# Top-2 gate of a 64-expert layer: eight-largest operation, exponentials and row sums on ScalarE, bias weights built behind the routing

## The chip, the cores and the metric

The kernel runs on one core of one Trainium2 chip. The metric is the device time of the program in microseconds, the median of several executions. It is one launch that holds a whole four-layer tower; the change touches one stage of it, the feed-forward part of the second layer.

## What is computed

The reference is a small language model tower over 2048 tokens (8 batches of 256) of width 128. The stage that is changed is this one (cut from the reference, names kept):

```python
def _L1_ffn_ref(x, Wg, bg, W1, b1, W2, b2, gamma, beta):
    B, S, D, H, E, K = (2, 256, 128, 512, 64, 2)
    probs = jax.nn.softmax(x @ Wg + bg, axis=-1)
    topk_vals, topk_idx = jax.lax.top_k(probs, K)
    sparse_w = jnp.sum(jax.nn.one_hot(topk_idx, E, dtype=probs.dtype) * topk_vals[..., None], axis=-2)
    h = jax.nn.relu(jnp.einsum('bsd,edh->bseh', x, W1) + b1)
    expert_out = jnp.einsum('bseh,ehd->bsed', h, W2) + b2
    out = jnp.einsum('bse,bsed->bsd', sparse_w, expert_out) + x
    ...
```

Each token gets 64 logits, its two largest probabilities and the two experts they belong to. Only those two experts are evaluated for a token, each weighted by its probability. The stages ahead (embedding, two attentions, a spline feed-forward) and behind (another attention, a recurrent network, a retention layer, a last gated layer) are the same in both kernels.

## The kernel before

Tokens lie on 128 partitions by 16 tiles (`NT` = 16), so a tile of all logits is 128 x 16 x 64 = 128x1024 elements. A stage is a block: every engine has its own program in it, and an all-engine barrier stands between two blocks. The stage `feed_forward1` is four blocks in a row.

1. `gate_top2`. PE makes the logits of the 16 tiles (two PSUM tiles `g_ps`, eight token tiles each). DVE adds the bias, takes the row maximum, subtracts it; ACT takes one exponential of the 128x1024 tile; DVE sums, divides, and then twice finds the largest probability, the first expert that has it (`pick[k]`, a one-hot tile 128x1024, found through index minus 64 where equal, minimum, equal again), and the dense weights `sparse` (one-hot times weight, both k added). POOL in the meantime copies the normalised tokens, the token number and each weight into `rows[k]`, the 132-wide rows to be scattered. SP starts the loads of the first 16 experts' weights (512 KB each).
2. `route`. DVE and PE turn the one-hot picks into a row number for each token and each k, `t.slot[k]`: counts per expert (PE, `rt_count`), overflow blocks, the rank among the tokens of that expert (PE, `rt_rank`), and sums over picks (`pick_sum`: a 128x1024 multiply and a 128x1024 reduction). As soon as `slot[0]` is there, POOL starts to scatter `rows[0]` to the DRAM tensor `tagged_in` with 16 indirect DMAs (`scatter_tagged`). DVE goes on meanwhile with `slot[1]` and with `block_expert`, the table of experts per block of 128 rows.
3. `expert_blocks`. POOL scatters `rows[1]` in 16 more indirect DMAs. PE and ACT turn `sparse` and make the weighted sum of the output biases `b2` with it. SP waits for all 32 scatters (`scattered`), then loads the first blocks of rows (`e_xb`); from then on PE, ACT, DVE, POOL and SP run the 96 expert blocks.
4. A normalisation with the gathered rows.

`Chain` (called `link`) makes DVE wait for its own last instruction before the next one. All instructions of DVE named below run in the order in which they stand in the code. `E` is 64, `X` the innermost axis, `bcast` and `rep` are broadcasts in the access pattern. Where the trace says `f_weight`, `f_pick`, `f_rows`, `rt_tmp`, the buffer numbers are left out.

Of the kernel before, what the change touches and what calls it, by code (L numbers as in the profile page):

```python
# [15 lines left out]
P = 128  # L16
# [673 lines left out]
OVER = 32  # L690


def route(nc, t, name, picks, scatter_first=None, rows=P, pickT=None):

# [2 lines left out]
    with ExitStack() as ctx:  # L699
# [62 lines left out]
        def _(dve):  # L762
# [21 lines left out]
                v.tensor_tensor(allp[:], picks[0][:], picks[1][:], ALU.add).then_inc(merged, 1)  # L784
            link(v.memset(zeros[:], 0.0))
            link(v.tensor_scalar(own[:], t.iota64[:], float(rows), None, ALU.mult))
            pick_sum(0, own, first)
            dve.wait_ge(counted, 1)

            link(v.tensor_scalar(counts[:], pc[:], -1.0, 1.0 / rows, ALU.add, ALU.mult))  # L790
# [741 lines left out]
BLOCKS2 = 96  # L1532
WR = 16
TAGGED = 4


def load_expert(sp, t, w12, w_in, e, u):
# [2 lines left out]
                 t.inp["experts_W12"][bass.ds(e, 1)].rearrange("o p x -> p (o x)")).then_inc(w_in[u], 16)  # L1540


def gate_top2(nc, t, pick, weight, sparse, rows, w12, w_in):

    with ExitStack() as ctx:
        sb = lambda n, s, d=F32: ctx.enter_context(nc.sbuf_tensor("g_" + n, s, d))
        pr, cand, best, tot = sb("pr", [P, NT, E]), sb("cand", [P, NT, E]), sb("best", [P, NT]), sb("tot", [P, NT])
        ps = [ctx.enter_context(nc.psum_tensor(f"g_ps{i}", [P, 8, E], F32)) for i in range(2)]
        scored, shifted, exped, chain_s, numbered, weight_ready = (
            t.sem("g_" + n) for n in ("scored", "shifted", "exped", "chain", "numbered", "weight_ready"))  # L1550
        tag = sb("tag", [P, 2, NT], I32)
        block = ctx.enter_context(nc.Block())

        @block.sync
        def _(sp):
            for u in range(WR):
                load_expert(sp, t, w12, w_in, u, u)

        @block.gpsimd
        def _(pool):  # L1560
            g = nc.gpsimd
            for k in range(2):
                g.iota(tag[:, k], pattern=[[1, NT]], base=k * N, channel_multiplier=NT).then_inc(numbered, 1)
                g.tensor_copy(rows[k][:, :, 0:D], t.xn[:])
                g.memset(rows[k][:, :, SHARE + 1:ROW], 0.0)
            for k in range(2):
                pool.wait_ge(numbered, k + 1)
                g.tensor_copy(rows[k][:, :, TAG].bitcast(I32), tag[:, k])
                pool.wait_ge(weight_ready, k + 1)
                g.tensor_copy(rows[k][:, :, SHARE], weight[k][:]).then_inc(numbered, 1)  # L1570
            pool.wait_ge(numbered, 4)

        @block.tensor
        def _(pe):
            for j in range(NT):
                last = nc.tensor.matmul(ps[j // 8][:, j % 8], t.xT[:, P * j:P * j + P], t.w["g_w"][:], start=True, stop=True)
            last.then_inc(scored, 1)

        @block.scalar
        def _(act):  # L1580
            act.wait_ge(shifted, 1)
            nc.scalar.activation(pr[:], pr[:], ACT.Exp).then_inc(exped, 1)

        @block.vector
        def _(dve):
            link = Chain(dve, chain_s)
            v = nc.vector
            dve.wait_ge(scored, 1)
            for i in range(2):
                link(v.tensor_tensor(pr[:, 8 * i:8 * i + 8], ps[i][:], rep(t.w["g_b"][:], 8), ALU.add))  # L1590
            link(v.tensor_reduce(best[:], pr[:], X, ALU.max))
            v.tensor_tensor(pr[:], pr[:], bcast(best[:], E), ALU.subtract).then_inc(shifted, 1)
            dve.wait_ge(exped, 1)
            link(v.tensor_reduce(tot[:], pr[:], X, ALU.add))
            link(v.reciprocal(tot[:], tot[:]))
            link(v.tensor_tensor(pr[:], pr[:], bcast(tot[:], E), ALU.mult))
            for k in range(2):
                v.tensor_reduce(weight[k][:], pr[:], X, ALU.max).then_inc(weight_ready, 1)
                dve.wait_ge(weight_ready, k + 1)
                link(v.tensor_tensor(cand[:], pr[:], bcast(weight[k][:], E), ALU.is_equal))  # L1600
                link(v.scalar_tensor_tensor(out=cand[:], in0=cand[:], scalar=-float(E), in1=rep(t.iota64[:], NT),
                                            op0=ALU.mult, op1=ALU.add))
                link(v.tensor_reduce(best[:], cand[:], X, ALU.min))
                link(v.tensor_tensor(pick[k][:], cand[:], bcast(best[:], E), ALU.is_equal))
                dst = sparse if k == 0 else cand
                link(v.tensor_tensor(dst[:], pick[k][:], bcast(weight[k][:], E), ALU.mult))
                if k == 0:
                    link(v.scalar_tensor_tensor(out=pr[:], in0=pick[0][:], scalar=-2.0, in1=pr[:], op0=ALU.mult, op1=ALU.add))
            link(v.tensor_tensor(sparse[:], sparse[:], cand[:], ALU.add))


def scatter_tagged(nc, t, rows, k, scattered):
# [204 lines left out]
def feed_forward1(nc, t):  # L1817
    with ExitStack() as ctx:
        sb = lambda n, s, d=F32: ctx.enter_context(nc.sbuf_tensor("f1_" + n, s, d))
        pick, weight = [sb(f"pick{k}", [P, NT, E]) for k in range(2)], [sb(f"weight{k}", [P, NT]) for k in range(2)]  # L1820
        sparse, rows = sb("sparse", [P, NT, E]), [sb(f"rows{k}", [P, NT, ROW]) for k in range(2)]
        out, w12 = sb("out", [P, NT, D]), sb("w12", [P, WR, 2 * HID])
        y = [rows[k][:].rearrange("p j d -> p (j d)")[:, 0:NT * D].rearrange("p (j d) -> p j d", d=D) for k in range(2)]
        w_in = [t.sem(f"f1_w_in{u}") for u in range(WR)]
        y_in = [t.sem(f"f1_y_in{g}") for g in range(4)]
        scattered = t.sem("f1_scattered")
        gate_top2(nc, t, pick, weight, sparse, rows, w12, w_in)

        def scatter_first(pool):
            pool.wait_ge(t.rows_blanked, t.rows_blanked_count)  # L1830
            scatter_tagged(nc, t, rows, 0, scattered)

        route(nc, t, "rt1", pick, scatter_first)
        expert_blocks(nc, t, rows, sparse, out, y, w12, w_in, scattered, y_in)

        def gathered(dve, g):
            o = out[:, 4 * g:4 * g + 4]
            for k in range(2):
                if k == 0:
                    dve.wait_ge(y_in[g], 32)  # L1840
# [925 lines left out]
```

## Time and profile before

| what | us |
|---|---|
| median of 3 runs | 1966.52 (1964.94 to 1967.86) |
| the profiled execution's own time | 1967.43 |
| its span (first to last instruction) | 1965.6 |
| block `gate_top2`, DVE's first to last instruction | 676.14 to 701.57 |
| block `route`, DVE's first instruction to `slot[0]` | 702.09 to 714.58 |
| 32 scatters on POOL, first start to last end | 715.49 to 761.42 |
| first transpose of an expert block on PE | 764.59 |

Over the whole span PE is busy 69%, DVE 57%, POOL 38% and ACT 33% of the time. These shares are means over many blocks with different limits, so they say nothing of the four blocks above; the rows of those blocks do. Times in the rows are from the start of the span. In a row of a timeline the first number is the start, the second the duration, and the bracket at its end the idle time of the engine before it with what ended it.

### The profile page before, as it was taken

What the parts mean: (1) busy time and instruction counts of PE and PEld (TensorE: products, weight loads), DVE (VectorE), ACT (ScalarE), POOL (GpSimd) and SP (SyncE); (2) the same over time, 40 slices, a digit from 0 to 9 for tenths busy, and PEclk for the clock granted to TensorE, in tenths of its full rate; (3) what the DMA queues carried; (4) which work ended last, traced back from release to release, by engine and by line L of the source; (5) the groups of instructions that cost most, each with busy time, mean ns of one, the idle gap of its engine ahead of it and who ended that gap; (6) DMA issues with size and microseconds to landing.
All of it is one profiled execution on the core that took longest, in us unless ns stands there. A gap on an engine that the chain in (4) does not pass through costs nothing. (4 is left out here: it accounts for less than half of the span.)

```text
span 1965.6 us, 60785 instructions
## 1 busy us (share of the span) xinstructions
PE 1348.8 (69%) x22862; PEld 1092.1 (56%) x22870; DVE 1125.3 (57%) x3872; ACT 651.2 (33%) x2380; POOL 748.7 (38%) x1612
## 2 busy tenths in 40 slices
PE   0899624576156315999379968888888888888442
PEld 0566413224134205999346637888888888888232
DVE  4455582695355673777657745555555555554763
ACT  4555321561123202444245622222222222222231
POOL 6333313681400334555435633333333333333211
PEclk9999856898578557999778985555555555555665
DMA  3650004304100313999100000000000000000001
GB/s 65 149 213 1 1 0 129 121 22 121 38 1 0 142 49 99 307 317 324 53 1 1 1 1 1 0 0 0 0 0 0 0 0 0 0 0 0 0 1 43
DMA packets 98709, 108.12 MB, mean 55 GB/s; under 512 B 30637, under 2 KB 76274, under 8 KB 98562
## 3 DMA queue, kind: packets, MB, share of 16 engines
q1 hardware_dynamic: 79298, 91.29, 14.7%
q0 software_dynamic: 6656, 9.55, 1.6%
q10 hardware_dynamic: 12672, 6.29, 1.2%
q8 instruction: 37, 0.61, 0.1%
q14 instruction: 46, 0.38, 0.1%
HBM read 83.74 MB, written 27.53 MB: 57 GB/s over the span
## 5 line engine op out<-in xcount | busy, mean ns | idle before, releaser
L2430 POOL COPY r_states<-gs_h 128x16 f32 x256 | 54.7, 214 | 380.4 <-DVE gs_h L2401 380.4
L2333 PE MATMUL gs_r<-gs_h,r_wh 128*128 128x8 bf16 x2048 | 97.7, 174 | 84.2 <-DVE gs_h L2401 84.2
L2419 POOL TENSOR_TENSOR gs_now<-gs_now 128x48 f32<-128x48 f32 x516 | 137.9, 267 | 20.2
L2361 ACT ACTIVATE gs_r<-gs_r 128x16 f32<-128x16 f32 x256 | 47.1, 184 | 276.7 <-PE gs_r L2333 276.7
L2401 DVE TENSOR_TENSOR_SCAN gs_h<-gs_weigh,gs_feed 128x48 f32<-128x48 f32 x256 | 65.9, 258 | 123.1 <-ACT gs_feed L2366 123.1
L2333 PEld LDWEIGHTS gs_r<-gs_h,r_wh 128*128 128x128 f16 x2048 | 74.8, 105 | 107.4 <-DVE gs_h L2401 107.4
L2394 DVE TENSOR_TENSOR gs_rh<-gs_r,gs_h 128x16 f32<-128x16 f32 x256 | 46.6, 182 | 150.7 <-ACT gs_r L2361 150.7
L1651 POOL DMA_INDIRECT expert_rows<-e_yb,e_xb x96 | 95.6, 996 | 95.6 <-DVE e_yb L1786 94.7
L2333 PE MATMUL gs_c<-gs_rleft,r_wh 128*128 128x8 bf16 x3072 | 118.0, 168 | 0.0
L2333 PE MATMUL gs_r<-gs_hleft,r_wh 128*128 128x8 bf16 x3072 | 118.0, 168 | 0.0
L2333 PE MATMUL gs_z<-gs_hleft,r_wh 128*128 128x8 bf16 x3072 | 117.8, 168 | 0.0
L668 POOL TENSOR_TENSOR a_prob<-a_prob,a_inv 128x512 f32<-128x512 f32 x64 | 66.2, 1041 | 109.1 <-DVE a_inv L631 109.1
L1688 PE MATMUL e_ph<-e_xbT,e_w1c 128*128 128x128 f32 x768 | 103.3, 278 | 0.0
L1697 PE MATMUL e_py<-f_w,e_hid 128*128 128x128 f32 x768 | 102.3, 277 | 0.0
L2333 PEld LDWEIGHTS gs_c<-gs_rleft,r_wh 128*128 128x128 f16 x3072 | 101.7, 104 | 0.0
L2333 PEld LDWEIGHTS gs_r<-gs_hleft,r_wh 128*128 128x128 f16 x3072 | 101.6, 104 | 0.0
L2333 PEld LDWEIGHTS gs_z<-gs_hleft,r_wh 128*128 128x128 f16 x3072 | 101.5, 104 | 0.0
L1778 DVE TENSOR_SCALAR e_hid<-e_ph,w_e_b 128x128 f32<-128x128 f32 x192 | 58.6, 346 | 66.2 <-PE e_ph L1688 65.9
L2333 PE MATMUL gs_c<-gs_rh,r_wh 128*128 128x8 bf16 x2048 | 96.2, 170 | 0.1
L1688 PEld LDWEIGHTS e_ph<-e_xbT,e_w1c 128*128 128x128 f32 x768 | 95.0, 195 | 0.1
L1697 PEld LDWEIGHTS e_py<-f_w,e_hid 128*128 128x128 f32 x768 | 94.3, 193 | 0.1
L1236 DVE COPY_PREDICATED sp_sel<-sp_reached,sp_tab 128x256 f32<-128x256 int32 x240 | 82.7, 431 | 16.7 <-ACT sp_sel L1108 16.7
(549 smaller groups left out, 3695.8 us busy)
## 6 DMA issues: line engine op xcount, KB each, us to landing
f_w<-in_experts_W_dram SPq DMA_DIRECT2D x96, 512.0 KB, 5.1
tagged_in<-blank SPq DMA_DIRECT2D x12, 528.0 KB, 6.8
e_xb<-tagged_in SPq DMA_DIRECT2D x96, 66.0 KB, 4.7
ex_xb<-sorted_in SPq DMA_DIRECT2D x24, 256.0 KB, 5.2
sorted_out<-ex_yb ACTq DMA_DIRECT2D x16, 256.0 KB, 2.9
sorted_in<-zeros SPq DMA_DIRECT2D x6, 512.0 KB, 6.0
sorted_out<-ex_ylate ACTq DMA_DIRECT2D x8, 256.0 KB, 3.2
f_rows<-expert_rows SPq DMA_DIRECT2D x8, 256.0 KB, 5.1
```

The lines of the kernel that those rows point to most:

```text
L668: nc.gpsimd.tensor_tensor(p, p, bcast(inv[:, g % 2, e], S), ALU.mult).then_inc(scaled, 1)
L1236: v.copy_predicated(sel[:, slot], reached[:, slot, 2 * q + c].bitcast(I32).unsqueeze(1).broadcast_to([P, 2, D]), tabs[use % BANKS][:, c]). ...
L1651: nc.gpsimd.indirect_dma_start(out=t.expert_rows, out_offset=bass.IndirectOffsetOnAxis(ap=xb[:, u, TAG:TAG + 1].bitcast(U32), axis=0), in_ ...
L1688: last = nc.tensor.matmul(ph[u % 2][c // 2][:, P * (c % 2):P * (c % 2) + P], w1c[:, u % KEEP, c], xbT[:, u % 2], start=True, stop=True)
L1697: last = nc.tensor.matmul(py[u % 2][:, 0:D], hid[:, u % 2, c], w2[:, u, c], start=c == 0, stop=c == C - 1)
L1778: last = v.tensor_scalar(hid[:, u % 2, c], ph[u % 2][1][:, P * (c - 2):P * (c - 2) + P], t.w["e_b1"][:, bass.ds(e, 1), c], 0.0, ALU.add, A ...
L2333: last = nc.tensor.matmul(bank[g][i][:, m * B:m * B + B], t.wh_parts[wpart][:, g, k, m * P:m * P + P], parts[hpart][:, k * B:k * B + B], s ...
L2361: nc.scalar.activation(r[:, i], bank[R][i][:], ACT.Sigmoid).then_inc(r_ready, 1)
L2394: v.tensor_tensor(rh[:, i], r[:, i], now_h, ALU.mult).then_inc(rp_ready[0], 1)
L2401: v.tensor_tensor_scan(h[:, nxt].rearrange("p w o -> p (w o)"), weigh[:, i].rearrange("p w o -> p (w o)"), feed[:, i].rearrange("p w o -> ...
L2419: g.tensor_tensor(now[k][:, slot].rearrange("p g w -> p (g w)"), full, full.bitcast(BF16)[:, 1:6 * W:2], ALU.subtract).then_inc(np_ready[k ...
L2430: g.tensor_copy(states[:, :, :, bass.ds(n, 1)].rearrange("p k b o -> p (k b o)"), h[:, (u + 1) % RH, :, 2]).then_inc(copied, 1)
```

## The change

Five edits in the one stage.

- The softmax is no longer made over the tile. The eight-largest operation (`v.max`, in the trace `MAX8`) takes the eight largest logits of a token tile, 16 times, on the logits themselves. PE signals after each half of the tiles, and DVE works on the first half while PE makes the second.
- ACT takes exp(second minus first) for all tokens at once (`gap`, 128x16), then for each of the 16 token tiles exp(logit minus largest) with the row sum taken by the accumulator (`tot`). The weights are 1/tot and gap/tot (two 128x16 operations of DVE at the end of the block).
- The search for the picks works on the logits and keeps the index minus 64 in `index[k]`; POOL's copies of the token numbers no longer stand between the copies of the weights.
- In `route`, `first[k]` (64-fold index times rows) is made from `index[k]` by one 128x16 operation each, in place of `pick_sum(k, own, first)`.
- `sparse` is made at the end of `route` (`gate_weights`, three 128x1024 operations), no longer in `gate_top2`.

```diff
-def route(nc, t, name, picks, scatter_first=None, rows=P, pickT=None):
+def route(nc, t, name, picks, scatter_first=None, rows=P, pickT=None, index=None, behind=None):
...
-            pick_sum(0, own, first)
+            if index is None:
+                pick_sum(0, own, first)
+            else:
+                for k in range(K):
+                    link(v.tensor_scalar(first[k][:], index[k][:], float(rows), float(rows * E), ALU.mult, ALU.add))
             dve.wait_ge(counted, 1)
...
             for k in range(1, K):
-                pick_sum(k, own, first)
+                if index is None:
+                    pick_sum(k, own, first)
                 pick_sum(k, base, more)
...
             dve.wait_ge(ids_ready, 1)
+            if behind is not None:
+                behind(link, tmp)
...
             for k in range(2):
                 pool.wait_ge(numbered, k + 1)
                 g.tensor_copy(rows[k][:, :, TAG].bitcast(I32), tag[:, k])
+            for k in range(2):
                 pool.wait_ge(weight_ready, k + 1)
                 g.tensor_copy(rows[k][:, :, SHARE], weight[k][:]).then_inc(numbered, 1)
...
         def _(pe):
             for j in range(NT):
                 last = nc.tensor.matmul(ps[j // 8][:, j % 8], t.xT[:, P * j:P * j + P], t.w["g_w"][:], start=True, stop=True)
-            last.then_inc(scored, 1)
+                if j % 8 == 7:
+                    last.then_inc(scored, 1)
...
         def _(act):
-            act.wait_ge(shifted, 1)
-            nc.scalar.activation(pr[:], pr[:], ACT.Exp).then_inc(exped, 1)
+            act.wait_ge(topped, 1)
+            nc.scalar.activation(gap[:], gap[:], ACT.Exp).then_inc(exped, 1)
+            for j in range(NT):
+                if j >= 2:
+                    act.wait_ge(summed, j - 1)
+                nc.scalar.activation(expd[:, j % 2], lg[:, j], ACT.Exp, bias=negtop[:, j:j + 1],
+                                     accum_out=tot[:, j:j + 1]).then_inc(summed, 1)
...
-            dve.wait_ge(scored, 1)
             for i in range(2):
-                link(v.tensor_tensor(pr[:, 8 * i:8 * i + 8], ps[i][:], rep(t.w["g_b"][:], 8), ALU.add))
-            link(v.tensor_reduce(best[:], pr[:], X, ALU.max))
-            v.tensor_tensor(pr[:], pr[:], bcast(best[:], E), ALU.subtract).then_inc(shifted, 1)
-            dve.wait_ge(exped, 1)
-            link(v.tensor_reduce(tot[:], pr[:], X, ALU.add))
-            link(v.reciprocal(tot[:], tot[:]))
-            link(v.tensor_tensor(pr[:], pr[:], bcast(tot[:], E), ALU.mult))
+                half = slice(8 * i, 8 * i + 8)
+                dve.wait_ge(scored, i + 1)
+                v.tensor_tensor(lg[:, half], ps[i][:], rep(t.w["g_b"][:], 8), ALU.add).then_inc(biased, 1)
+                dve.wait_ge(biased, i + 1)
+                for j in range(8 * i, 8 * i + 8):
+                    last = v.max(top[:, j], lg[:, j])
+                link(last)
+            v.tensor_scalar(negtop[:], top[:, :, 0], -1.0, None, ALU.mult)
+            v.tensor_tensor(gap[:], top[:, :, 1], top[:, :, 0], ALU.subtract).then_inc(topped, 1)
             for k in range(2):
-                v.tensor_reduce(weight[k][:], pr[:], X, ALU.max).then_inc(weight_ready, 1)
-                dve.wait_ge(weight_ready, k + 1)
-                link(v.tensor_tensor(cand[:], pr[:], bcast(weight[k][:], E), ALU.is_equal))
+                link(v.tensor_tensor(cand[:], (lg, rest)[k][:], bcast(top[:, :, k], E), ALU.is_equal))
                 link(v.scalar_tensor_tensor(out=cand[:], in0=cand[:], scalar=-float(E), in1=rep(t.iota64[:], NT),
                                             op0=ALU.mult, op1=ALU.add))
-                link(v.tensor_reduce(best[:], cand[:], X, ALU.min))
-                link(v.tensor_tensor(pick[k][:], cand[:], bcast(best[:], E), ALU.is_equal))
-                dst = sparse if k == 0 else cand
-                link(v.tensor_tensor(dst[:], pick[k][:], bcast(weight[k][:], E), ALU.mult))
+                link(v.tensor_reduce(index[k][:], cand[:], X, ALU.min))
+                link(v.tensor_tensor(pick[k][:], cand[:], bcast(index[k][:], E), ALU.is_equal))
                 if k == 0:
-                    link(v.scalar_tensor_tensor(out=pr[:], in0=pick[0][:], scalar=-2.0, in1=pr[:], op0=ALU.mult, op1=ALU.add))
-            link(v.tensor_tensor(sparse[:], sparse[:], cand[:], ALU.add))
+                    link(v.scalar_tensor_tensor(out=rest[:], in0=pick[0][:], scalar=LOWEST, in1=lg[:], op0=ALU.mult, op1=ALU.add))
+            dve.wait_ge(summed, NT)
+            v.reciprocal(weight[0][:], tot[:]).then_inc(weight_ready, 1)
+            dve.wait_ge(weight_ready, 1)
+            dve.wait_ge(exped, 1)
+            v.tensor_tensor(weight[1][:], gap[:], weight[0][:], ALU.mult).then_inc(weight_ready, 1)
+            dve.wait_ge(weight_ready, 2)
...
+        def gate_weights(link, tmp):
+            link(nc.vector.tensor_tensor(sparse[:], pick[0][:], bcast(weight[0][:], E), ALU.mult))
+            link(nc.vector.tensor_tensor(tmp[:], pick[1][:], bcast(weight[1][:], E), ALU.mult))
+            link(nc.vector.tensor_tensor(sparse[:], sparse[:], tmp[:], ALU.add))
...
-        route(nc, t, "rt1", pick, scatter_first)
+        route(nc, t, "rt1", pick, scatter_first, index=index, behind=gate_weights)
```

On DVE, in the block `gate_top2`, these are the instructions before from the exponential (on ACT, ahead of `g_tot`) to the end of the first pick; the second pick repeats the rows from `f_weight` to `g_cand<-f_pick` without the subtraction, and adds the two products.

```order
L1594 TENSOR_REDUCE g_tot<-g_pr 128x16
L1595 RECIPROCAL g_tot<-g_tot 128x16
L1596 TENSOR_TENSOR g_pr<-g_pr,g_tot 128x1024
L1598 TENSOR_REDUCE f_weight<-g_pr 128x16
L1600 TENSOR_TENSOR g_cand<-g_pr,f_weight 128x1024
L1601 SCALAR_TENSOR_TENSOR g_cand<-g_cand,iota 128x1024
L1603 TENSOR_REDUCE g_best<-g_cand 128x16
L1604 TENSOR_TENSOR f_pick<-g_cand,g_best 128x1024
L1606 TENSOR_TENSOR f_sparse<-f_pick,f_weight 128x1024
L1608 SCALAR_TENSOR_TENSOR g_pr<-f_pick,g_pr 128x1024
```

In the changed kernel DVE has this from the second half of the logits to the end of the first pick, and the two operations that close the block.

```order
L1608 TENSOR_TENSOR g_lg<-g_ps,w_g_b 128x512
L1611 MAX g_top<-g_lg 128x8 x8
L1613 TENSOR_SCALAR g_negtop<-g_top 128x16
L1614 TENSOR_TENSOR g_gap<-g_top 128x16
L1616 TENSOR_TENSOR g_cand<-g_lg,g_top 128x1024
L1617 SCALAR_TENSOR_TENSOR g_cand<-g_cand,iota 128x1024
L1619 TENSOR_REDUCE f_index<-g_cand 128x16
L1620 TENSOR_TENSOR f_pick<-g_cand,f_index 128x1024
L1622 SCALAR_TENSOR_TENSOR g_rest<-f_pick,g_lg 128x1024
...
L1624 RECIPROCAL f_weight<-g_tot 128x16
L1627 TENSOR_TENSOR f_weight<-g_gap,f_weight 128x16
```

The large operations for softmax, for the two maxima and for `sparse` are gone from this block; four per pick and the subtraction remain.

At the end of `route` DVE had, behind the last `slot`, only the making of `block_expert`. It now has these rows; the last three are new there.

```order
L778 CAST slot<-rt_rank 128x16
L814 TENSOR_TENSOR rt_cmp<-rt_ovend,iota 1x2048
L816 TENSOR_REDUCE rt_ids<-rt_cmp 1x32
L817 TENSOR_SCALAR rt_ids<-rt_ids 1x32
L818 COPY rt_ids<-iota 1x64
L819 CAST block_expert<-rt_ids 1x96
L1850 TENSOR_TENSOR f_sparse<-f_pick,f_weight 128x1024
L1851 TENSOR_TENSOR rt_tmp<-f_pick,f_weight 128x1024
L1852 TENSOR_TENSOR f_sparse<-f_sparse,rt_tmp 128x1024
```

The making of `sparse` has moved behind both slots and `block_expert`, into the time in which POOL issues the first 16 scatters.

## Rows read from the trace of the kernel before

**Rows 1.** Timeline of PE, from the logits to the first expert block:
```profile
669.04 7.06 PE L1576 MATMUL g_ps<-w_g_w,xT 128*128 128x64 f32 x32 [1.10 <-PEq L300]
703.37 1.03 PE L727 MATMUL rt_count<-rt_all,ones 128*128 128x64 bf16 x16 [27.27 <-DVE rt_all L784]
...
705.05 3.96 PE L738 MATMUL rt_rank<-rt_all,ones 128*128 128x448 bf16 x22
...
764.59 1.04 PE L1680 MATMUL e_turn<-ident,e_xb 128*128 128x128 f32 x2 [16.78 <-DMA e_xb<-tagged_in]
```

**Rows 2.** Timeline of DVE in the block `gate_top2`:
```profile
676.14 1.42 DVE L1590 TENSOR_TENSOR g_pr<-g_ps,w_g_b 128x512 f32<-128x512 f32 x2 [9.37 <-PE g_ps L1576]
...
681.19 1.22 DVE L1594 TENSOR_REDUCE g_tot<-g_pr 128x16 f32<-128x1024 f32 x1 [1.12 <-ACT g_pr L1582]
682.45 0.25 DVE L1595 RECIPROCAL g_tot<-g_tot 128x16 f32<-128x16 f32 x1
...
685.25 1.22 DVE L1600 TENSOR_TENSOR g_cand<-g_pr,f_weight 128x1024 f32<-128x1024 f32 x1
...
700.35 1.22 DVE L1609 TENSOR_TENSOR f_sparse<-f_sparse,g_cand 128x1024 f32<-128x1024 f32 x1
```

**Rows 3.** Timeline of DVE in the block `route`:
```profile
702.09 1.23 DVE L784 TENSOR_TENSOR rt_all<-f_pick 128x1024 bf16<-128x1024 f32 x1 [0.52 <-PEq L1545]
...
703.65 1.23 DVE L767 TENSOR_TENSOR rt_tmp<-f_pick,rt_own 128x1024 f32<-128x1024 f32 x1
...
706.16 0.22 DVE L790 TENSOR_SCALAR rt_counts<-rt_count 128x64 f32<-128x64 f32 x1
...
711.21 1.28 DVE L772 TENSOR_TENSOR rt_tmp<-f_pick,rt_rank 128x512 f32<-128x512 f32 x2
...
714.41 0.17 DVE L778 CAST slot<-rt_rank 128x16 uint32<-128x16 f32 x1
...
723.28 2.28 DVE L809 TENSOR_TENSOR rt_cmp<-rt_ovend,iota 1x2048 f32<-1x2048 f32 x1
...
728.32 0.20 DVE L814 CAST block_expert<-rt_ids 1x96 int32<-1x96 f32 x1
```

**Rows 4.** Timeline of POOL: the weights' copies, then the scatters:
```profile
685.27 1.27 POOL L1570 COPY f_rows<-f_weight 128x16 f32<-128x16 f32 x1 [11.76 <-DVE f_weight L1598]
686.47 0.21 POOL L1568 COPY f_rows<-g_tag 128x16 int32<-128x16 int32 x1
...
715.49 1.36 POOL L1615 DMA_INDIRECT tagged_in<-f_rows,slot  x1 [20.14 <-DVE slot L778]
717.15 0.98 POOL L1615 DMA_INDIRECT tagged_in<-f_rows,slot  x1 [0.31 <-issue]
...
723.55 2.86 POOL L1615 DMA_INDIRECT tagged_in<-f_rows,slot  x1 [0.30 <-issue]
...
740.91 1.34 POOL L1615 DMA_INDIRECT tagged_in<-f_rows,slot  x1 [2.99 <-POOLq L699]
```

**Rows 5.** Timeline of DVE in the third layer's attention, its eight-largest operations:
```profile
1008.50 0.71 DVE L1980 MAX8 q_top<-q_rs 128x8 f32<-128x16 f32 x8
```

**Rows 6.** Timeline of ACT in the first attention, exponential with row sum:
```profile
62.45 0.47 ACT L589 ACTIVATE a_prob<-a_score,a_low 128x256 f32<-128x256 f32 x1
62.81 0.20 ACT L589 ACTIVATION_READ_ACCUMULATOR a_prob<-a_score,a_low 128x1 f32 x1
```

**Rows 7.** Groups by line and form, ACT's table loads of one attention line:
```profile
L1450 ACT ACT_TABLE_LOAD x4 | 5.1, 1283 | 0.1
```

**Rows 8.** Timeline of DVE and POOL in the first layer's `route`:
```profile
296.18 2.28 DVE L809 TENSOR_TENSOR rt_cmp<-rt_ovend,iota 1x2048 f32<-1x2048 f32 x1
297.01 2.45 POOL L843 DMA_INDIRECT sorted_in<-f_xf,slot  x1 [42.80 <-DVE slot L778]
```

**Rows 9.** Busy time by stretch (last columns: PE clock, DMA share, GB/s):
```profile
692.00:702.00 10.00, 0.00 (x0) 0.00 (x0) 9.33 (x8) 0.00 (x0) 1.27 (x1) 0.50 0.01 2
706.00:709.00 3.00, 3.00 (x21) 1.62 (x18) 2.62 (x12) 0.00 (x0) 0.00 (x0) 0.98 0.00 0
```

More of the change, by code:

```diff
@@ L1534 @@
 TAGGED = 4
+LOWEST = -1e30
 def load_expert(sp, t, w12, w_in, e, u):
@@ L1540, in load_expert, with gate_top2 @@
                  t.inp["experts_W12"][bass.ds(e, 1)].rearrange("o p x -> p (o x)")).then_inc(w_in[u], 16)
-def gate_top2(nc, t, pick, weight, sparse, rows, w12, w_in):
+def gate_top2(nc, t, pick, weight, index, rows, w12, w_in):
     with ExitStack() as ctx:
         sb = lambda n, s, d=F32: ctx.enter_context(nc.sbuf_tensor("g_" + n, s, d))
-        pr, cand, best, tot = sb("pr", [P, NT, E]), sb("cand", [P, NT, E]), sb("best", [P, NT]), sb("tot", [P, NT])
+        lg, rest, cand, expd = sb("lg", [P, NT, E]), sb("rest", [P, NT, E]), sb("cand", [P, NT, E]), sb("expd", [P, 2, E])
+        top, negtop = sb("top", [P, NT, 8]), sb("negtop", [P, NT])
+        gap, tot = sb("gap", [P, NT]), sb("tot", [P, NT])
         ps = [ctx.enter_context(nc.psum_tensor(f"g_ps{i}", [P, 8, E], F32)) for i in range(2)]
-        scored, shifted, exped, chain_s, numbered, weight_ready = (
-            t.sem("g_" + n) for n in ("scored", "shifted", "exped", "chain", "numbered", "weight_ready"))
+        scored, biased, topped, exped, summed, chain_s, numbered, weight_ready = (
+            t.sem("g_" + n) for n in ("scored", "biased", "topped", "exped", "summed", "chain", "numbered", "weight_ready"))
         tag = sb("tag", [P, 2, NT], I32)
@@ L1826, in feed_forward1 @@
         scattered = t.sem("f1_scattered")
-        gate_top2(nc, t, pick, weight, sparse, rows, w12, w_in)
+        index = [sb(f"index{k}", [P, NT]) for k in range(2)]
+        gate_top2(nc, t, pick, weight, index, rows, w12, w_in)
+        def gate_weights(link, tmp):
+            link(nc.vector.tensor_tensor(sparse[:], pick[0][:], bcast(weight[0][:], E), ALU.mult))
+            link(nc.vector.tensor_tensor(tmp[:], pick[1][:], bcast(weight[1][:], E), ALU.mult))
+            link(nc.vector.tensor_tensor(sparse[:], sparse[:], tmp[:], ALU.add))
         def scatter_first(pool):
```

## The prediction, made before the changed kernel was timed

> **What bounds the kernel now.** I read the timeline engine by engine, from PE's logits to the first expert block, since shares of the span mix this stage with all the others. Begin with PE [rows 1]. It makes the logits from 669.04 for 7.06 us, then idles 27.27 us until DVE has the picks, counts and ranks until 709.01, and does not start the expert blocks before 764.59, when rows loaded from `tagged_in` arrive. So PE does not set the pace here. On DVE [rows 2] the reader is to see a chain without holes: 676.14 to 701.57, where only ACT's exponential leaves 1.12 us. Then, 0.52 us later, the block `route` runs, again without holes, until `slot[0]` is there at 714.41 + 0.17 = 714.58 [rows 3]. POOL takes over [rows 4]: it had waited 20.14 us for `slot`, issues 16 scatters from 715.49 until 740.91 - 2.99 = 737.92, passes the barrier and issues 16 more from 740.91; then come the landing, the row loads and PE. The chain is thus DVE (gate, route to `slot[0]`), POOL (32 scatters), DMA, PE. What is taken from DVE ahead of 714.58 moves all that follows; what DVE does behind it runs beside POOL.
>
> **The change, part by part.** Before, DVE needs 701.57 - 676.14 = 25.43 us in the gate [rows 2]. A large operation (128x1024, or a reduction of it) costs its pitch: twelve lie between 685.25 and 700.35, so 15.10 / 12 = 1.258 us each. Eighteen such operations, the reciprocal, the bias pair and ACT's exponential make up the 25.43.
>
> After, from the same 676.14 (the last logit comes no earlier):
> - Bias of the second half: half of 1.42, with the link 0.72. The first half (its bias and eight maxima) runs while PE makes the second: its logits are there after half of 7.06 us, near 672.6, and it takes some 1.9 us, so it is done near 674.5. Cover left: 1.6 us.
> - Eight maxima of 64 logits. The trace has them only for 16 values, eight in 0.71 us [rows 5]. A 128x64 operation costs 0.22 against 0.17 for a 128x16 one [rows 3], so 0.05 more at each: 0.71 + 8 x 0.05 = 1.1. Bounds: 0.7 (width costs nothing) and 2.0 (no overlap, 8 x 0.25). I take 1.1, being nearest to the rows of the same operation; with the link 1.13.
> - `negtop` and `gap`, 128x16 at 0.17 each: 0.34.
> - Nine large operations, 9 x 1.258 = 11.32.
> - Reciprocal 0.25, product 0.17, their waits: 0.49.
>
> Sum 14.00, so 25.43 - 14.00 = **11.4 us** less. Two costs come with it. First, DVE now waits at the end for ACT's 16 row sums. ACT starts at 676.14 + 0.72 + 1.13 + 0.34 = 678.33 and DVE asks 11.32 later, at 689.65. In the first attention ACT's exponential with row sum takes 0.47 for 256 values and 0.20 for reading the sum, the second starting 0.36 after the first [rows 6]; taken one after the other, with 0.05 between, that is 0.72 each, 16 x 0.72 = 11.5 us, plus 0.2 for the gap: 690.0. That upper bound costs 0.4. With the overlap of these rows (the next one 0.09 after the sum is begun) 16 x 0.45 = 7.2 suffices, and 64 values are fewer than 256. I take nothing; cover some 4 us. Second, POOL's copies of the weights were in mid-block; now they follow DVE's last results and stand before the barrier. One costs 0.21 when nothing hinders it (the token numbers' copy, same shape) and 1.27 when it begins as a large operation of DVE does [rows 4]; no large one runs then. I take 0.3 with its start; bounds 0 and 1.5.
>
> In `route` the own-row sum ahead of the counts, 706.16 - 703.65 = 2.51 us [rows 3], becomes two 128x16 operations, 2 x 0.21. DVE would then be ready at 704.07, but PE's counts end at 703.37 + 1.03 = 704.40 [rows 1]; with 0.06 for the handover the next row starts at 704.46, and **1.7 us** are won, 0.4 lost to a wait that the sum had hidden. The next thing that can be late is the ranks: DVE wants them at 711.21 - 1.70 = 709.51 and PE ends them at 709.01. The cover is 0.5 us. It needs PE's clock as before: 0.50 of full (1.2 GHz) up to about 706, then 0.98 (2.4 GHz) while the ranks run [rows 9]; were it to stay at 1.2, the last 3.0 us could double, at a cost of 2.5.
>
> Behind `slot[0]` DVE loses another 2.51 us (own-row sum of k = 1) and gains the three products for `sparse`, 3.77. Its tail was 728.52 - 714.58 = 13.9 us [rows 3] and becomes 15.2; POOL's 16 scatters last to 23.3 us behind `slot[0]`, so 8 us of cover remain, and the barrier does not move by it.
>
> But the three products can hinder POOL's issuing. An undisturbed scatter costs 0.98, with 0.30 to the next (717.15), and 2.86 where it begins 0.27 us into the 2.28 us comparison `rt_cmp`, both of whose inputs lie in SBUF: it ends 0.85 after that comparison does [rows 3, 4]. The first layer shows the same, 2.45, ending 1.00 after `rt_cmp` [rows 8]. Laying the new order along this: scatters begin 0.91, 2.57, 3.86, 5.13, 6.41 us behind `slot[0]`; `rt_cmp` now runs from 6.19 to 8.47, so the fifth is held as the seventh was, by the same 1.9. The next start at 9.62, 10.90, 12.18; the products run from 11.46 to 12.68 to 13.94 to 15.2. The third one is held 0.5, after which POOL starts just as the next product does; at 717.15, where by the order and the pitch (714.58 + 0.04 + 2 x 1.258 = 717.13) a sum of `route` had just begun, that did no harm. I take 0.5; bounds 0 and 3.7, the whole length of the products.
>
> A rule beside this. The Trainium skill, SBUF — State Buffer, section Who interferes with whom, says that a DVE instruction with two SBUF inputs contends with a GpSimd instruction that reads SBUF, and infers that descriptor generation is spared, since it needs the write side. By that inference the 0.5 is nothing and 0.5 us more are won; the two long scatters of this trace speak against it, and the measurement decides.
>
> Nothing else is in the way of earlier scatters: the loads of 16 experts' weights are over (DMA 1% busy, 2 GB/s, from 692 to 702) [rows 9], and scatters will start near 703.
>
> Sum: 11.4 - 0.3 + 1.7 - 0.5 = **12.3 us**. Against the profiled execution's own 1967.43 (span 1965.6 and 1.8 around it) that is 1955.1; the median shown is 0.9 lower, so 1966.52 - 12.3 = **1954.2**.
>
> **The rivals.**
> - *The products hold up POOL at each scatter* (up to 3.7 in place of 0.5): gain 9.1, time 1957.4. For: two held scatters. Against: the undisturbed scatter at 717.15 began 0.02 behind such a two-input operation [rows 4]. Chance 0.12.
> - *DVE waits for something that I gave cover*: ranks at the lower clock (2.5), maxima at 0.25 each (0.9), or ACT's sums (0.4): gain 8.5 to 11.9, around 1956.5. Chance 0.10.
> - *No change*: the gain is taken back where rows must wait anyway, as for weights in flight. It would need a transfer or barrier that ends last whatever DVE does; PE waits 16.78 us for rows alone, and the weights are 70 us old by then [rows 1, 9]. Time 1966.5, chance 0.04.
> - *Slower*: ACT's sixteen sums become the chain. If each brought a table load of 1.283 us [rows 7] on top of 0.45, they would take 16 x 1.73 + 0.2 = 27.9 us from 678.33, to 706.2, or 16.6 past DVE's request: 12.3 - 16.6 = 4.3 slower, 1970.8. It begins to cost at 0.70 a tile and decides the sign at (11.3 + 12.3) / 16 = 1.48. Against: the exponential before kept DVE waiting 1.12 us in all, less than one load [rows 2], and sum and exponential in the first attention stand 0.36 apart with no room for one [rows 6]. Chance 0.02.
>
> **How the numbers follow.** The forecast has 0.72. Its own best case is a width-free maximum (0.4), no copy on the path (0.3), no held scatter (0.5): gain 13.5; runs of one kernel spread about 1.5 below the median, so 1951.5. Upward I go to the first rival with as much spread, 1958.8; beyond lie the last two and mishaps in company. Faster by over 0.2% (3.9 us, about what a measurement tells from no change): 0.93; within: 0.05; slower: 0.02.
>
> **What the new profile would show.** `MAX8` eight in 1.1 us; first large comparison of DVE near 678.3; its last operation in the gate near 690.1; ACT done with the sums near 686; `route` begins near 691; the counts' first use leaves a hole of 0.4; `slot[0]` 10.8 us behind `route`'s first row (12.5 before); one scatter lengthened by `rt_cmp` and one by 0.5; first transpose of the experts near 752.3; behind it everything as before. Wrong would be: a hole on DVE before the reciprocal, a hole before `rt_rank`'s first use, several scatters over 1 us between the products, or a distance from `slot[0]` to the first transpose beyond 50.0 + 0.5 by more than 1 us.

## The result, and the profile after

The changed kernel takes 1955.58 us (median of 4, 1952.84 to 1955.86) against 1967.19 for the kernel before (median of 4, one run more than at the time of the prediction): ratio 0.9938, 95% interval 0.9921 to 0.9956, so 12 us or 0.6% faster. The forecast was 1954.2, a gain of 12.3.

Timeline of DVE in the changed kernel, gate, routing and what follows `slot[0]` (same columns as before):

```profile
674.27 1.11 DVE L1611 MAX8 g_top<-g_lg 128x8 f32<-128x64 f32 x8
677.04 0.69 DVE L1608 TENSOR_TENSOR g_lg<-g_ps,w_g_b 128x512 f32<-128x512 f32 x1 [1.66 <-PE g_ps L1587]
677.76 1.11 DVE L1611 MAX8 g_top<-g_lg 128x8 f32<-128x64 f32 x8
...
679.10 1.22 DVE L1616 TENSOR_TENSOR g_cand<-g_lg,g_top 128x1024 f32<-128x1024 f32 x1
...
690.41 0.25 DVE L1624 RECIPROCAL f_weight<-g_tot 128x16 f32<-128x16 f32 x1
690.70 0.18 DVE L1627 TENSOR_TENSOR f_weight<-g_gap,f_weight 128x16 f32<-128x16 f32 x1
691.67 1.23 DVE L784 TENSOR_TENSOR rt_all<-f_pick 128x1024 bf16<-128x1024 f32 x1 [0.80 <-PEq L1553]
...
694.10 0.23 DVE L794 TENSOR_SCALAR rt_counts<-rt_count 128x64 f32<-128x64 f32 x1 [0.48 <-PE rt_count L727]
...
697.89 1.22 DVE L768 TENSOR_REDUCE rt_more<-rt_tmp 128x16 f32<-128x1024 f32 x1
699.22 1.29 DVE L772 TENSOR_TENSOR rt_tmp<-f_pick,rt_rank 128x512 f32<-128x512 f32 x2
...
702.42 0.17 DVE L778 CAST slot<-rt_rank 128x16 uint32<-128x16 f32 x1
...
708.73 2.28 DVE L814 TENSOR_TENSOR rt_cmp<-rt_ovend,iota 1x2048 f32<-1x2048 f32 x1
...
714.00 1.23 DVE L1850 TENSOR_TENSOR f_sparse<-f_pick,f_weight 128x1024 f32<-128x1024 f32 x1
```

They answer to [rows 2, 3]. The first half of the logits is done at 674.27 + 1.11, 1.66 us before the second arrives. Eight maxima take 1.11. The last maximum search, reciprocal and product follow without a hole, so ACT's sums are not waited for. The holes that are left are 0.80 at the barrier, 0.48 before the counts, and 0.07 in front of L772: 699.22 less the reduction's end at 699.11 and the usual gap of 0.04.

POOL, the weights' copies and the scatters (to be held against [rows 4]):

```profile
690.73 0.42 POOL L1581 COPY f_rows<-f_weight 128x16 f32<-128x16 f32 x2 [16.27 <-DVE f_weight L1624]
703.49 1.36 POOL L1634 DMA_INDIRECT tagged_in<-f_rows,slot  x1 [12.34 <-DVE slot L778]
...
709.00 2.86 POOL L1634 DMA_INDIRECT tagged_in<-f_rows,slot  x1 [0.30 <-issue]
...
714.72 1.36 POOL L1634 DMA_INDIRECT tagged_in<-f_rows,slot  x1 [0.30 <-issue]
716.38 0.97 POOL L1634 DMA_INDIRECT tagged_in<-f_rows,slot  x1 [0.30 <-issue]
...
729.27 0.97 POOL L1634 DMA_INDIRECT tagged_in<-f_rows,slot  x1 [2.99 <-POOLq L699]
...
748.41 0.97 POOL L1634 DMA_INDIRECT tagged_in<-f_rows,slot  x1 [0.30 <-issue]
```

The scatter that meets `rt_cmp` is 2.86 as before. One scatter meets the first product 0.72 us after that product has begun and takes 1.36. The next two, at 716.38 and 717.65, begin in the last 0.1 us of the second and of the third product (which end at 716.49 and 717.74) and take 0.97. The second burst begins with 0.97, where [rows 4] had 1.34.

PE, which answers to [rows 1], and the last of ACT's 16 sums:

```profile
669.86 7.06 PE L1587 MATMUL g_ps<-w_g_w,xT 128*128 128x64 f32 x32 [1.10 <-PEq L300]
692.96 1.04 PE L727 MATMUL rt_count<-rt_all,ones 128*128 128x64 bf16 x16 [16.03 <-DVE rt_all L784]
...
694.64 4.47 PE L738 MATMUL rt_rank<-rt_all,ones 128*128 128x448 bf16 x22
...
752.63 1.05 PE L1699 MATMUL e_turn<-ident,e_xb 128*128 128x128 f32 x2 [13.30 <-DMA e_xb<-tagged_in]
```
```profile
684.31 0.33 ACT L1598 ACTIVATE g_expd<-g_lg,g_negtop 128x64 f32<-128x64 f32 x1
684.54 0.19 ACT L1598 ACTIVATION_READ_ACCUMULATOR g_expd<-g_lg,g_negtop 128x1 f32 x1
```

To compare runs without the noise of the other stages I use one distance, **D**: from PE's first logit matmul to its first transpose of the expert blocks. It was 764.59 - 669.04 = 95.55 and is 752.63 - 669.86 = 82.77.

| piece of D | before | after | measured | forecast |
|---|---|---|---|---|
| first logit to DVE's start on the last half | 7.10 | 7.18 | +0.1 | 0 |
| DVE in the gate from there | 25.43 | 13.84 | -11.6 | -11.4 |
| barrier, with POOL's copies | 0.52 | 0.80 | +0.3 | +0.3 |
| routing to `slot[0]` | 12.49 | 10.92 | -1.6 | -1.7 |
| first 16 scatters | 22.42 | 22.79 | +0.4 | +0.5 |
| second 16 scatters | 20.51 | 20.11 | -0.4 | 0 |
| handovers, barrier, landing of the rows | 7.08 | 7.13 | 0.0 | 0 |
| D | 95.55 | 82.77 | -12.8 | -12.3 |

The spans differ by 12.1. The rest lies outside: the stages ahead reach the first logit 0.8 us later in this execution, and behind the first transpose the two kernels take 1201.0 and 1200.9. All of the gain is in the stage.

### The profile page after: what moved, and what is told of

It is laid out like the page before. It is cut to its first block and busy times, and to the rows that moved or that the text cites. A ratio compares the mean times of both kernels' runs of the same rounds, so it can differ in the third digit from the quotient of the medians.

```text
span 1953.5 us, 60839 instructions
## 1 busy us (share of the span) xinstructions
PE 1354.3 (69%) x22870; PEld 1094.6 (56%) x22870; DVE 1115.7 (57%) x3883; ACT 654.8 (34%) x2412; POOL 744.7 (38%) x1612
## 5 line engine op out<-in xcount | busy, mean ns | idle before, releaser
L2358 PE MATMUL gs_r<-gs_h,r_wh 128*128 128x8 bf16 x2048 | 97.7, 174 | 84.3 <-DVE gs_h L2426 84.3
```

Of the source, the lines that this page charges most:

```text
L2358: last = nc.tensor.matmul(bank[g][i][:, m * B:m * B + B], t.wh_parts[wpart][:, g, k, m * P:m * P + P], parts[hpart][:, k * B:k * B + B], s ...
```

## The experiments

All start from the changed kernel and are profiled; e1, e7 and e8 were also timed in five rounds beside the kernel before.

### e1: the changed kernel once more

No edit.

> The changed kernel once more, to see how far the stage itself repeats. I measure a stage by the distance D from the start of the first logit matmul to the start of the first transpose of the expert blocks: 95.55 us in the profiled kernel before (764.59 - 669.04), 82.77 in the changed one (752.63 - 669.86). If the gain is made in this stage and is fixed by instruction durations, D is 82.8 within 0.2 and the time is 11 to 13 us under the kernel before. If the profile of the changed kernel was a lucky alignment of POOL's scatters with DVE's operations, D moves by 0.5 or more and so do the lengthened scatters.

Timeline of PE, then of POOL (the two scatters over 1 us behind the first):

```profile
667.34 7.06 PE L1587 MATMUL g_ps<-w_g_w,xT 128*128 128x64 f32 x32 [1.10 <-PEq L300]
...
749.98 0.48 PE L1699 MATMUL e_turn<-ident,e_xb 128*128 128x128 f32 x1 [13.19 <-DMA e_xb<-tagged_in]
```
```profile
706.46 2.86 POOL L1634 DMA_INDIRECT tagged_in<-f_rows,slot  x1 [0.30 <-issue]
...
712.17 1.36 POOL L1634 DMA_INDIRECT tagged_in<-f_rows,slot  x1 [0.30 <-issue]
```

D = 82.64, and the same two scatters are long by the same amounts. Time 1954.66, ratio 0.9944 (0.9931 to 0.9958). The alignment of POOL with DVE is no luck: both start from `slot[0]`. The first logit starts at 667.34 here, at 669.86 in the profile above and between 665.84 and 670.40 over all the experiments: it is the stages ahead that spread, and D is the better measure.

### e2: the three products back in the gate

```diff
             dve.wait_ge(weight_ready, 2)
+            products(link, cand)
...
-        route(nc, t, "rt1", pick, scatter_first, index=index, behind=gate_weights)
+        route(nc, t, "rt1", pick, scatter_first, index=index)
```

> The three products for the bias weights are put back at the end of the gate; all else as changed. If moving them pays their DVE time and costs one held scatter: gate +3.77, POOL's weight copies no longer behind DVE's last result -0.3, the one scatter of 1.36 back to 0.97 -0.4, so D = 82.8 + 3.1 = 85.9. If the products behind the routing cost POOL as much as they cost DVE, D stays at 82.8.

```profile
667.64 7.06 PE L1587 MATMUL g_ps<-w_g_w,xT 128*128 128x64 f32 x32 [1.10 <-PEq L300]
...
753.41 0.47 PE L1700 MATMUL e_turn<-ident,e_xb 128*128 128x128 f32 x1 [13.24 <-DMA e_xb<-tagged_in]
```

D = 85.77, 3.0 to 3.1 above the changed kernel, as expected. The scatter of 1.36 at the products is gone, and POOL's copies (now 1.48 for the two, the first product beside them) no longer lengthen the barrier: DVE idles 0.51 there. So the move is worth 3.77 less 0.3 less 0.4, and the rival in which the products cost POOL what DVE saves is out.

### e3: one signal for both halves of the logits

```diff
-                dve.wait_ge(scored, i + 1)
+                dve.wait_ge(scored, 2)
```

> DVE waits for both halves of the logits before it begins with the first. If the first half's bias and maxima are hidden behind PE, they now stand on the path: 0.72 + 1.13 = 1.85 us, D = 84.6. If the eight-largest operations can overlap with something else, or PE was held up by DVE's reading of its PSUM, D changes by less than 1, to at most 83.7.

```profile
668.47 7.06 PE L1587 MATMUL g_ps<-w_g_w,xT 128*128 128x64 f32 x32 [1.10 <-PEq L300]
...
754.01 0.48 PE L1699 MATMUL e_turn<-ident,e_xb 128*128 128x128 f32 x1 [16.73 <-DMA e_xb<-tagged_in]
```
```profile
700.41 1.28 DVE L772 TENSOR_TENSOR rt_tmp<-f_pick,rt_rank 128x512 f32<-128x512 f32 x2 [0.90 <-PE rt_rank L738]
```

D = 85.54, 2.8 more, where 1.85 was expected. Of these, 1.8 are what was expected: from the first logit to the first large comparison it is 679.49 - 668.47 = 11.02 against 9.24. Another 0.8 is a wait that I had not put into the sum: DVE asks for the ranks and PE is late (0.90 here, 0.07 in the changed kernel). The last 0.2 stands behind the scatters, in the barrier and the landing of the rows, and has no cause shown. The ranks are the step that the prediction had called the next thing that can be late, with 0.5 us of cover; see below.

### e4: both own-row sums kept in the routing

```diff
-        route(nc, t, "rt1", pick, scatter_first, index=index, behind=gate_weights)
+        route(nc, t, "rt1", pick, scatter_first, behind=gate_weights)
```

> The routing gets back both of its own-row sums, in place of the 128x16 operations on the index. If only the first is on the path and it had hidden the wait for the counts: the changed kernel's two small operations (0.41) and its hole of 0.48 go, 2.51 come, and the wait of 0.07 for the ranks goes: D = 82.8 + 1.55 = 84.3. If the second sum counted too (POOL or the barrier waiting for DVE's tail), D = 86.8. If nothing was won there, since the ranks are late anyway, D = 82.8.

```profile
670.40 7.06 PE L1587 MATMUL g_ps<-w_g_w,xT 128*128 128x64 f32 x32 [1.10 <-PEq L300]
...
754.75 0.90 PE L1699 MATMUL e_turn<-ident,e_xb 128*128 128x128 f32 x2 [16.19 <-DMA e_xb<-tagged_in]
```
```profile
696.27 0.22 DVE L794 TENSOR_SCALAR rt_counts<-rt_count 128x64 f32<-128x64 f32 x1
```

D = 84.35 (expected 84.3). The counts' first use has no hole, as in [rows 3]. Only the first sum was on the path and only 1.6 of its 2.5 us were to be had; the second, behind `slot[0]`, was worth nothing.

### e5: ACT's row sums made three times

```diff
-            for j in range(NT):
-                if j >= 2:
-                    act.wait_ge(summed, j - 1)
-                nc.scalar.activation(expd[:, j % 2], lg[:, j], ACT.Exp, bias=negtop[:, j:j + 1],
-                                     accum_out=tot[:, j:j + 1]).then_inc(summed, 1)
+            for n in range(3 * NT):
+                j = n // 3
+                if n >= 2:
+                    act.wait_ge(summed, n - 1)
+                nc.scalar.activation(expd[:, n % 2], lg[:, j], ACT.Exp, bias=negtop[:, j:j + 1],
+                                     accum_out=tot[:, n % 3, j:j + 1]).then_inc(summed, 1)
```

> ACT makes each of the 16 row sums three times (48 exponentials with accumulator in place of 16; the result is that of the third). In the changed kernel they take 0.33 each from 679.34 and end at 684.73, and DVE asks at 690.41, so the cover is 5.7 us. If the cover is as the rows show: 48 x 0.33 = 15.8, which is 10.1 past the end of DVE's search less the cover, 15.9 - 11.1 = 4.8 late, and D = 82.8 + 4.8 = 87.6. If something other than ACT's sums ends last there (POOL's copies, or DVE's small operations), D grows by clearly less than 4.

```profile
670.18 7.06 PE L1587 MATMUL g_ps<-w_g_w,xT 128*128 128x64 f32 x32 [1.10 <-PEq L300]
...
758.92 0.95 PE L1700 MATMUL e_turn<-ident,e_xb 128*128 128x128 f32 x2 [16.60 <-DMA e_xb<-tagged_in]
```
```profile
695.75 0.25 DVE L1625 RECIPROCAL f_weight<-g_tot 128x16 f32<-128x16 f32 x1 [5.05 <-ACT g_expd L1599]
...
705.44 1.29 DVE L772 TENSOR_TENSOR rt_tmp<-f_pick,rt_rank 128x512 f32<-128x512 f32 x2 [0.99 <-PE rt_rank L738]
```

DVE waits 5.05 us for ACT (expected 4.8), and D = 88.74: 82.77 + 5.05 + 0.92, the last again the wait for the ranks (0.99, of which 0.07 was there before). So ACT's cover in the changed kernel is what its rows say, 690.41 - 684.73 = 5.7 us, and the place at which it ends is the reciprocal. The price of one sum in such a row of 16 is 0.33 us.

### e6: the long comparison reads one of its inputs from PSUM

```diff
+            link(v.tensor_copy(pc[0:1, 0:OVER], t.iota64[0:1, 0:OVER]))
             link(v.tensor_tensor(cmp[:], ovend[0:1].unsqueeze(1).broadcast_to([1, OVER, E]),
-                                 t.iota64[0:1, 0:OVER].unsqueeze(2).broadcast_to([1, OVER, E]), ALU.is_le))
+                                 pc[0:1, 0:OVER].unsqueeze(2).broadcast_to([1, OVER, E]), ALU.is_le))
```

> The numbers 0 to 31 that the 1x2048 comparison of the routing reads are first copied to a PSUM tile, so that the comparison has one input in SBUF in place of two; nothing else changes. If an operation of DVE with two SBUF inputs holds a scatter that begins in it, the scatter of 2.86 us becomes 0.97, the one held by a product may move or vanish (+-0.4), and D = 82.8 - 1.9 = 80.9 (80.4 to 81.3); in the first layer's routing the scatter of 2.45 becomes 0.97 to 1.0 as well, 1.5 us more on the whole. If the scatter is long for another reason (the length of the operation, writing of SBUF, the descriptor queue), it stays above 2.5 and D stays at 82.8.

Timelines of PE, then of DVE and of POOL, the first row of each in the first layer's routing:

```profile
667.94 7.06 PE L1588 MATMUL g_ps<-w_g_w,xT 128*128 128x64 f32 x32 [1.10 <-PEq L300]
...
748.71 1.04 PE L1700 MATMUL e_turn<-ident,e_xb 128*128 128x128 f32 x2 [16.25 <-DMA e_xb<-tagged_in]
```
```profile
294.39 2.27 DVE L815 TENSOR_TENSOR rt_cmp<-rt_ovend,rt_count 1x2048 f32<-1x2048 f32 x1
...
707.00 2.27 DVE L815 TENSOR_TENSOR rt_cmp<-rt_ovend,rt_count 1x2048 f32<-1x2048 f32 x1
```
```profile
295.00 1.11 POOL L851 DMA_INDIRECT sorted_in<-f_xf,slot  x1 [42.63 <-DVE slot L778]
...
708.33 0.97 POOL L1635 DMA_INDIRECT tagged_in<-f_rows,slot  x1 [0.30 <-issue]
```

D = 80.77. The comparison is as long as before (2.27), and of the 16 scatters beside DVE's work only the first, which meets a sum of the routing, is above 1 us. The copy to PSUM has also moved the comparison by 0.2 us, so that a scatter now begins 0.05 us into it; that one proves nothing, since a scatter that begins 0.02 into an operation with two inputs in SBUF goes free as well (717.15 in [rows 4]). Two others do: the one at 708.33 begins 1.33 into the comparison and takes 0.97, and in the first layer one begins 0.61 into it and takes 1.11, where 2.45 had stood beside the other form [rows 8]. What makes the scatter long is thus not the length of DVE's operation nor its write, but that both of its inputs are in SBUF.

The first 16 scatters take 2.3 us less than in the changed kernel: 1.9 at the comparison, and 0.4 because the scatter at the first product now begins in its last 0.10 us, an alignment that this edit did not aim at. D is only 2.0 lower, for the landing of the rows takes 0.3 longer (3.54 from the end of the last scatter to the first transpose, 3.25 in the changed kernel), which stays unexplained. In the first layer the distance from `slot` to the first transpose of rows is 1.2 us shorter (26.24 against 27.41; 26.03 in e7 against 27.47 in e1). The one execution took 1951.04.

### e7: that, and the small operations of the gate's end moved into the routing

On top of e6:

```diff
-            dve.wait_ge(summed, NT)
-            v.reciprocal(weight[0][:], tot[:]).then_inc(weight_ready, 1)
-            dve.wait_ge(weight_ready, 1)
-            dve.wait_ge(exped, 1)
-            v.tensor_tensor(weight[1][:], gap[:], weight[0][:], ALU.mult).then_inc(weight_ready, 1)
-            dve.wait_ge(weight_ready, 2)
...
+            if shares is not None:
+                shares(link)
             dve.wait_ge(counted, 1)
...
+        def shares(link):
+            v = nc.vector
+            link(v.reciprocal(weight[0][:], tot[:]))
+            link(v.tensor_tensor(weight[1][:], gap[:], weight[0][:], ALU.mult))
+            nc.vector.sem_inc(weight_ready, 1)
```

POOL's two copies of the weights now stand ahead of its wait for `slot[0]`.

> The comparison with one SBUF input, as in the run before, and besides the reciprocal, the product for the second weight and POOL's two copies of the weights are moved from the end of the gate into the routing, in front of DVE's wait for the counts. In the changed kernel those two small operations cost 0.46 on DVE, POOL's copies lengthen the barrier by 0.28, and DVE has a hole of 0.48 before the counts. If a hole can be filled for nothing: D = 80.9 - 0.7 = 80.2, and with 1.5 from the first layer's routing the time is 4 us under the changed kernel, 16 under the kernel before. If the small operations only push the counts' use back (the hole is not where they stand), D = 80.6 to 80.9.

```profile
665.84 7.06 PE L1588 MATMUL g_ps<-w_g_w,xT 128*128 128x64 f32 x32 [1.10 <-PEq L300]
...
746.06 0.90 PE L1694 MATMUL e_turn<-ident,e_xb 128*128 128x128 f32 x2 [13.41 <-DMA e_xb<-tagged_in]
```
```profile
686.87 1.23 DVE L786 TENSOR_TENSOR rt_all<-f_pick 128x1024 bf16<-128x1024 f32 x1 [0.52 <-PEq L1558]
...
689.46 0.23 DVE L798 TENSOR_SCALAR rt_counts<-rt_count 128x64 f32<-128x64 f32 x1
...
694.78 1.28 DVE L774 TENSOR_TENSOR rt_tmp<-f_pick,rt_rank 128x512 f32<-128x512 f32 x2 [0.30 <-PE rt_rank L740]
```

D = 80.22 (expected 80.2). The barrier is back at 0.52, the two small operations fill the hole before the counts, and 0.3 of it is given back where DVE waits for the ranks. So against e6 it is 0.55 where 0.7 was expected; that D came out right is in part because e6 lay 0.1 under its own forecast. Time 1952.28 (5 runs, 1950.18 to 1954.61), ratio 0.9931 (0.9918 to 0.9945) to the kernel before. That is 2.4 us under e1 and 3.3 under the changed kernel as first timed, where I had expected 4. By the profiles of e1 and e7 it is 2.4 in D and 1.4 in the first layer, more than the medians show. It has the lowest median of the versions timed in rounds, but the intervals of the ratios overlap, and the runs alone do not separate it from the changed kernel.

### e8: PE is given work ahead of the ranks and ahead of the experts

On top of e7:

```diff
+            pe.wait_ge(chain_s, 8)
+            for j in range(9):
+                nc.tensor.matmul(ps[0][:, 0], t.xT[:, P * j:P * j + P], t.w["g_w"][:], start=True, stop=True)
...
+            for n in range(30):
+                if n == 24:
+                    pe.wait_ge(scattered, 32 * NT)
+                nc.tensor.matmul(py[0][:, 0:P], t.ident[:], t.ident[:], start=True, stop=True)
             turn_rows(0, 0, 0)
```

The results of these matmuls are not used.

> The previous version (comparison in PSUM, weights' small operations in the routing), and PE is given matmuls whose results nobody reads: nine of the logit form late in the gate, just ahead of the routing, and 24 + 6 of 128x128 between the bias products and the first rows of the experts. In the runs so far DVE's wait for the ranks came and went with PE's clock: none where it rose 2.6 us after PE's start in the routing, 0.07, 0.30, 0.90 and 0.99 where it rose later; and the first two or three expert blocks run at 1.2 GHz (1.91 us for eight matmuls, 1.06 later). If work ahead of a stretch brings the clock up for it: the ranks end before DVE asks, D = 80.2 - 0.3 = 79.9, and the first expert blocks take 1.06 per eight matmuls at once, 1.5 to 2.5 us less from the first transpose to the end; time about 1950. If the clock rises only with work of that stretch, or the idle time in between lets it fall again: D = 80.2 or more (more if the nine matmuls hold up the barrier), no gain behind the first transpose, time 1952 or slightly more.

```profile
669.95 7.06 PE L1588 MATMUL g_ps<-w_g_w,xT 128*128 128x64 f32 x32 [1.10 <-PEq L300]
686.74 4.10 PE L1593 MATMUL g_ps<-w_g_w,xT 128*128 128x64 f32 x18 [9.74 <-DVE g_cand L1620]
...
748.31 2.93 PE L1735 MATMUL e_py<-ident 128*128 128x128 f32 x12 [8.44 <-DMA tagged_in<-f_rows,slot]
751.03 0.57 PE L1697 MATMUL e_turn<-ident,e_xb 128*128 128x128 f32 x2
```

It brought less than was hoped, and half of that was lost again. Ahead of the ranks it did next to nothing: the granted clock was 0.50 all through the nine matmuls (686.70 to 690.80), and DVE still waited 0.21 for the ranks (0.30 in e7). Ahead of the experts it did: the first eight matmuls of a block take 1.16 us, and from the first transpose to the first statistics of the normalisation behind the experts it is 947.4 - 751.0 = 196.4 us instead of 198.1 in e7 (944.2 - 746.1). But D rose by 0.86 to 81.08: 0.7 because the last six unused matmuls, at a granted clock of 0.50 (1.2 GHz), end only as the first transpose begins, and 0.15 at the barrier (0.68 against 0.52). Net, from first logit to those statistics, 277.5 against 278.4. Time 1952.69 (ratio 0.9928, 0.9914 to 0.9941): no difference to e7 that can be measured.

## Why the prediction was right, step by step

- **The chain** DVE, POOL, rows, PE was right: what DVE saves before `slot[0]` arrives at PE to 0.1 us (e2, e4, e5; 0.2 in e3), what it saves behind it does not arrive (e4).
- **The gate**, -11.4 against -11.6. The eight maxima at 1.1 (measured 1.11), nine large operations at 1.258 (679.10 to 690.41, 11.31) and the first half's cover of 1.6 us (1.66) came as worked out. The 0.2 is the small operations: they overlap (679.00 to 679.10), and I had priced each at its duration.
- **ACT's sums.** I took nothing and gave bounds of 0.45 and 0.72 each; one takes 0.33, and the cover is 5.7 us, not 4. e5 shows what happens past it. The rival that ends slower is out by its own condition, 1.48 a tile.
- **POOL's copies** +0.3: confirmed (0.80 against 0.52), and e2 and e7 each give it back.
- **The routing**, -1.7 against -1.6. The hole before the counts was foreseen at 0.4 and is 0.48. The ranks had no cover of 0.5 but none: PE ends them 6.15 us after its first count matmul (694.64 + 4.47 - 692.96), where [rows 1] gave 5.64. This is the second rival's mechanism at 0.07 of its 2.5 us, and one of the prediction's own signs of being wrong, a hole before the ranks' first use, in the small. It grew to 0.90 and 0.99 in e3 and e5.
- **The products beside the scatters.** I took 0.5 and the row says 0.4: the scatter meets the product 0.51 before its end and ends 0.85 after it, as with `rt_cmp`; I had added the whole 0.97 behind it. The prediction had the next scatter start with the next product, as at 717.15. It starts 0.11 us before the second product ends instead (716.38, end 716.49) and ends 0.86 after it, so by the same rule it loses nothing; the one at 717.65 likewise. The Trainium skill (SBUF — State Buffer, section Who interferes with whom) infers that a two-input operation spares descriptor generation; for these indirect scatters that does not hold (2.86 and 1.36 in place of 0.97 in e1, and 0.97 at 708.33 in e6 with one input moved). The rule of the same section of the Trainium skill, that such an operation contends with a GpSimd instruction that reads SBUF, fits POOL's copies of 128x16: 1.27 us beside such an operation, 0.21 without [rows 4]. That a scatter falls under it because its offsets are read from SBUF is a reading that no run tried alone.
- **Missed** was the second burst's first scatter, 0.4. At 740.91 it had met DVE's copy of 128x512 that began at 740.77; now that copy begins at 728.76, has about 0.1 us left at 729.27, and the scatter takes 0.97. That this is a hold is inferred from these two alignments; it was not tried alone, and a copy has only one input, so it can't be told by the account of e6.
- **Where luck helped.** The time came within 1.4 us of the forecast, the gain within 0.7, because two misses point in opposite ways. The stage gained 12.8, 0.5 more than the sum, most of it the missed scatter. The medians differ by 11.6 only; in the two profiled executions 0.8 of the difference to 12.8 lies in the stages ahead, which spread by more than that from run to run.

Left open: why PE's clock rises when it does. Windows of the two kernels show the granted clock in the routing, first the changed kernel, then the kernel before, whose next stretch, at 0.98, is in [rows 9] (columns: stretch, length, busy time of PE, PE's weight loads, DVE, ACT and POOL, clock, DMA share, GB/s):

```profile
695.00:697.00 2.00, 2.00 (x8) 0.92 (x7) 1.76 (x8) 0.00 (x0) 0.00 (x0) 0.56 0.03 8
697.00:699.20 2.20, 2.11 (x16) 1.16 (x14) 2.08 (x2) 0.00 (x0) 0.00 (x0) 1.00 0.00 0
```
```profile
703.40:706.00 2.60, 2.38 (x20) 1.55 (x22) 2.51 (x3) 0.00 (x0) 0.00 (x0) 0.50 0.03 6
```

It went from 1.2 to 2.4 GHz about 2.7 us after PE's first matmul of the routing before, and some 3.8 us after it now, with the same instructions on PE. In e3 and e5, where DVE's wait was longest, it came only some 5.5 us after. The idle time ahead was 27 us before, 16 now, 17.8 in e3 and 21.1 in e5, but 19.5 in e2, where the clock rose after 3.7 us, so idle time alone does not order them. e8 shows that matmuls ahead do not settle it either.

## What to carry to other kernels

Find the one engine that ends last at each handover and count on it alone: here 25 us of DVE fell to 14, because every large operation ahead of the handover was on the path, while the same operation behind it was free. Where a wait on a second engine is hidden by work that is about to be removed, price that wait (0.5 of 2.5 us here) and look at the next one, which had lost its cover too. Where POOL issues indirect DMAs one after another on the path, look at which operations of VectorE with two inputs in SBUF run beside them: moving one input of one comparison to PSUM took away a hold of 1.9 us here, where the three products, placed behind `slot[0]`, cost 0.4 in all.

## What the runs showed of the hardware

- An indirect scatter on POOL takes 0.97 us and the next starts 0.30 later. One that starts well inside an operation of DVE with both inputs in SBUF ends 0.85 us after that operation: 2.86 beside the 2.28 us comparison, 1.36 beside a product. The first of a row ends 0.99 to 1.01 after it. One that starts in the last 0.1 us of the operation, or within 0.02 us of its start, takes its 0.97. With one of the inputs in PSUM and the same length, the scatters take 0.97 (e6, at 708.33).
- The eight-largest operation on 128x64 costs 0.14 us in a row of eight (1.11 us), on 128x16 0.09 [rows 5]: the width adds 0.05.
- An exponential of 128x64 with its row sum costs 0.33 us in a row of them, with a wait for the one before the last; three times as many took 5.05 us past the request, so the price holds.
- The granted clock of PE stayed at 0.50 (1.2 GHz) through the 7 us of the logits before, through 4.1 us of back-to-back matmuls in e8, and in the changed kernel through all 10.7 us of the transposes of `sparse` and the bias products (728.58 to 739.33); in the kernel before the same bias products ran at 1.00 and took 4.05 us in place of 7.19. In the routing it rose to 2.4 GHz 2.7 us after the first matmul before, 3.8 in the changed kernel and e1, and some 5.5 in e3 and e5. Its time of rising moved DVE's wait for the ranks between 0 and 0.99 us.
